# Output norm's scale pass moved to GpSimd, scores finished in their own iteration, weights put on the rows, first table sent before the self terms

**Profile.** One profiled execution on the slowest core, in us unless ns is written; L12 is line 12 of the kernel. 1 busy time (PEld: TensorE's weight loads), 2 busy tenths in 40 slices (PEclk: granted clock), 3 DMA queues, 4 the chain that ended last, 5 costly groups with the idle time before them and its releaser, 6 DMA issues.

```text
span 16969.9 us, 229741 instructions
## 1 busy us (share of the span) xinstructions
PE 11370.0 (67%) x49229; PEld 7779.8 (46%) x49230; DVE 9502.1 (56%) x26798; ACT 6183.2 (36%) x12956; POOL 9134.2 (54%) x9349
## 2 busy tenths in 40 slices
PE   6999996777777777777777777533333455555675
PEld 4666664444444444444444444322222333333454
DVE  3322225777777777777777777523322433333786
ACT  1111113666666666666666666200000011111000
POOL 5666663555555555555555555366666566666000
PEclk9999998888898888888888898655555555555555
DMA  4555554333333333333333333111111111111111
GB/s 133 175 172 174 173 172 132 106 105 104 106 109 106 106 108 105 106 107 105 104 108 105 106 108 105 42 23 23 23 23 23 37 46 46 46 46 45 53 49 41
DMA packets 903508, 1530.65 MB, mean 90 GB/s; under 512 B 190915, under 2 KB 511460, under 8 KB 901797
## 3 DMA queue, kind: packets, MB, share of 16 engines
q1 hardware_dynamic: 590788, 885.95, 15.7%
q0 software_dynamic: 312672, 644.17, 14.0%
HBM read 1134.45 MB, written 394.93 MB: 90 GB/s over the span
## 4 chain that ended last, share of the span: by engine, by line
PE 28%; ACT 19%; issue 15%; another core or an unknown queue 10%; DVE 9%; POOL 8%; DMA 4%; DVEq 2%; POOLq 2%; SPq 1%; ACTq 1%
ACT arena L827 10%; POOL arena L1173 8%; PE psum L967 6%; PE psum L956 4%; DVE acc L431 3%; PE psum L1030 3%; PE psum L1019 3%; PE psum L1043 3%; DMA arena<-table,idx_blk 3%; PE psum L1010 3%; ACT arena L833 2%; PE psum L1002 2%; PE psum L1032 2%; ACT arena L842 2%
## 5 line engine op out<-in xcount | busy, mean ns | idle before, releaser
L1173 POOL DMA_INDIRECT arena<-table,idx_blk x6464 | 6329.4, 979 | 2727.3 <-issue 1946.5
L431 DVE TENSOR_TENSOR acc<-acc,psum 64x128 f32 (+2 forms) x6464 | 2040.8, 316 | 3270.2 <-remote 1680.0
L956 PE MATMUL psum<-arena 128*64 128x128 f32 x6464 | 1563.1, 422 | 1596.7 <-DVE arena L424 910.5
L827 ACT ACTIVATE arena<-arena 128x128 f32<-128x128 f32 x6464 | 2616.1, 490 | 14.6 <-DVE arena L642 14.6
L1220 POOL TENSOR_TENSOR arena<-arena,mb 128x1024 f32<-128x1024 f32 x404 | 953.6, 2360 | 2859.3 <-DVE arena L650 2848.6
L956 PEld LDWEIGHTS psum<-arena 128*64 128x64 f32 x6464 | 1247.5, 221 | 2013.7 <-issue 1383.7
L577 DVE SCALAR_TENSOR_TENSOR arena<-psum,cols,arena 128x512 f32<-128x512 f32 x1616 | 1207.9, 747 | 1371.9 <-ACT arena L833 986.2
L1173 POOL DMA_INDIRECT arena<-table1q,idx_dst x1616 | 1670.7, 1034 | 499.0 <-issue 499.0
L1010 PE MATMUL psum<-arena,wvu 128*128 128x512 f32 x3232 | 1860.8, 661 | 0.0
L967 PE MATMUL psum<-ke,arena 64*128 64x256 f32 x3232 | 1526.3, 651 | 173.0 <-DMA arena<-in_edge_t 141.1
L1030 PEld LDWEIGHTS psum<-head_ones,arena 128*128 128x128 f32 x6464 | 878.4, 206 | 1503.4 <-issue 1098.1
(11 more groups left out here) (170 smaller groups left out, 14983.8 us busy)
## 6 DMA issues: line engine op xcount, KB each, us to landing
kept_keys<-arena SPq DMA_DIRECT2D x404, 512.0 KB
arena<-kept_keys SPq DMA_DIRECT2D x404, 512.0 KB
arena<-in_edge_t SPq DMA_DIRECT2D x808, 128.0 KB
kept_hot<-arena SPq DMA_DIRECT2D x404, 256.0 KB
arena<-table,idx_blk POOLq DMA_INDIRECT x6464
arena<-kept_hot SPq DMA_DIRECT2D x404, 256.0 KB
kept_rows<-arena SPq DMA_DIRECT2D x404, 132.0 KB
arena<-kept_rows SPq DMA_DIRECT2D x404, 132.0 KB, 2.1
```

What stands on the lines that cost most here:

```text
L431: V.tensor_tensor(at_, at_, sums, ALU.add).then_inc(added, 1)
L827: A.activation(to, at_, ACT.Identity, bias=shift[z][:, n:n + 1], scale=rstd[z][:, n:n + 1]).then_inc(normed, 1)
L956: last = M.matmul(psum[0:D, z, t * WIN:(t + 1) * WIN], rows[s][:, t, :], onehot[z][:, t, :], start=True, stop=True)
L1173: K.indirect_dma_start(out=dst[:, t, :], out_offset=None, in_=table, in_offset=bass.IndirectOffsetOnAxis(ap=idx[:, t:t + 1], axis=0)).then ...
```

**Timings so far.**

| what | value |
| --- | --- |
| median of 3 runs | 16950.45 us |
| the profiled execution: its time, its span | 16971.67 us, 16969.9 us |
| PE, DVE, ACT, POOL busy | 67%, 56%, 36%, 54% of the span |
| set-up, 0 to 176 us | DVE busy 93.69 us |
| layer 0, 176 to 2768 us | PE busy 2328.45 of 2592 us, granted clock 0.99 |
| layer 2, 10750 to 13336 us | POOL busy 1614.98 of 2586 us, granted clock 0.54 |

**Reference program.**

```python
# layer 0: normalised sum over edges
out = segment_sum((x @ W)[src] * norm[:, None], dst)
# layer 1, for each of 4 heads ("edge network")
alpha = concat([K_v[dst] * K_v[src], K_v[dst] * K_E]) * scale
gate  = sigmoid(ln(alpha, ln_g, ln_b))
m     = (concat([V_v[src], V_E]) @ Wu + bu) * gate
m     = leaky(ln(m @ Wm + bm, mln_g, mln_b))     # the output norm
head  = segment_sum(m, dst)
# layer 2
out = segment_sum(relu(x[src] @ W + b), dst)
# layer 3: attention by cosine
e   = beta * sum(nh[src] * nh[dst], -1)          # scoring
p   = exp(e - segment_max(e, dst)[dst])
out = segment_sum(x[src] * p, dst) / segment_sum(p, dst)   # weighing
```

**Modification.** In the edge network, the product of the output with its inverse root leaves VectorE; GpSimd does it just before it adds the bias, as soon as the small steps of that iteration are done, and VectorE waits for an older one of these products before it writes the roots again. In scoring, TensorE takes the dot products of a group in the iteration that transposes it, and VectorE scales the sums at once. In weighing, VectorE multiplies the rows (64 features and a one) by the scores in one instruction; the one-hot matrices of layer 0 are loaded from DRAM beside the rows, into four buffers, and the sums have four PSUM banks where they had two. The table of layer 0 is stored before the self terms are computed.

```diff
--- before.py
+++ after.py
@@ -181,7 +181,6 @@
 
         top[0] = 0
         onehot = [view(G * WIN, [G, WIN]) for _ in range(2)]
-        rows = [view(G * D, [G, D]) for _ in range(U)]
         rows3 = [view(G * ROW3, [G, ROW3]) for _ in range(U)]
         edge0 = [view(G * P, [G, P], (D, P)) for _ in range(2)]
         keys0 = [view(G * H * D, [G * H * D]) for _ in range(2)]
@@ -196,11 +195,15 @@
         pen = view(T + 1, [T + 1])
         fwd = view(T, [T])
         seg = view(T, [T])
+        kept_hots = onehot + picked
+        weighted = [fwd[:, s * G * SUM3:(s + 1) * G * SUM3].rearrange("p (t n) -> p t n", t=G) for s in range(U)]
         eq = view(T, [T])
         ends = view(8, [8])
         ids_b = view(2 * P, [2 * P])
         max_b = view(2 * P, [2 * P])
         scr_b = view(2 * P, [2 * P])
+        assert top[0] >= NP + NC * D
+        rows = [view(G * D, [G, D]) for _ in range(U)]
         assert top[0] <= ARENA
 
         top[0] = 2 * G * WIN
@@ -620,6 +623,7 @@
                 root, var = rstd[z], variance[z]
                 if now[2]:
                     dve.wait_ge(normed, Q * (i - 1))
+                after(dve, chain2, i - 4)
                 small_step(V.tensor_tensor(d2, st[:, :, 1], st[:, :, 4], ALU.subtract))
                 small_step(V.tensor_tensor(sm, st[:, :, 1], st[:, :, 4], ALU.add))
                 small_step(V.scalar_tensor_tensor(m2, st[:, :, 2], P * EPS1, st[:, :, 5], ALU.add, ALU.add))
@@ -646,9 +650,6 @@
                     gate_m(2)
                 if inside or i + 1 < NG:
                     product(k + (s + 1) // U, (s + 1) % U)
-                if now[3]:
-                    V.tensor_tensor(y[odd], o_sb[odd], root[:, Q:2 * Q].unsqueeze(2).to_broadcast([P, Q, D]),
-                                    ALU.mult).then_inc(chain2, 1)
                 add(0)
                 add(1)
                 if now[1]:
@@ -706,19 +707,13 @@
                 dve.wait_ge(a_dots, g + 1)
                 V.tensor_tensor(picked[z], psum[:, 2 + z, :].rearrange("p (t w) -> p t w", t=G), onehot[z],
                                 ALU.mult).then_inc(a_pick, 1)
-                if inside or g >= 1:
-                    after(dve, a_red, g)
-                    scale_score(g - 1, (s - 1) % U)
                 dve.wait_ge(a_pick, g + 1)
                 after(dve, a_score, g - 1)
                 V.tensor_reduce(e_raw[z], picked[z], AX, ALU.add).then_inc(a_red, 1)
-
-            def scale_score(g, s):
+                dve.wait_ge(a_red, g + 1)
                 V.tensor_tensor(score[:, bass.ds(g * G, G)].unsqueeze(2), e_raw[s % 2].unsqueeze(2),
                                 rows3[s][:, :, SUM3:ROW3], ALU.mult).then_inc(a_score, 1)
             steps(dve, score_step, NG, U)
-            dve.wait_ge(a_red, NG)
-            scale_score(NG - 1, U - 1)
             dve.wait_ge(a_score, NG)
             link(V.tensor_scalar(score, score, beta3[:, 0:1], None, ALU.mult), mark="scores")
 
@@ -760,14 +755,17 @@
                              psum[0:SUM3, s, t * WIN:(t + 1) * WIN])
 
             def weigh(g, k, s, inside):
-                after(dve, b_sums, g - 1)
-                for t in range(G):
-                    V.tensor_scalar(onehot[s % 2][:, t, :], iota_f[:, :], rel[:, bass.ds(g * G + t, 1)],
-                                    score[:, bass.ds(g * G + t, 1)], ALU.is_equal, ALU.mult).then_inc(b_hot, 1)
-                if inside or g >= 1:
-                    add3(g - 1, (s + 1) % 2)
+
+                after(dve, b_sums, g - U + 1)
+                dve.wait_ge(b_in[s], 32 * (k + 1))
+                V.tensor_tensor(weighted[s], rows3[s][:, :, 0:SUM3],
+                                score[:, bass.ds(g * G, G)].unsqueeze(2).to_broadcast([P, G, SUM3]),
+                                ALU.mult).then_inc(b_hot, 1)
+                if inside or g >= 2:
+                    add3(g - 2, (s + 2) % U)
             steps(dve, weigh, NG, U)
-            add3(NG - 1, 1)
+            add3(NG - 2, (NG - 2) % U)
+            add3(NG - 1, (NG - 1) % U)
             dve.wait_ge(b_added, T)
 
 
@@ -1117,10 +1115,8 @@
 
             def score_step(g, k, s, inside):
                 turn3(g, k, s)
-                if inside or g >= 1:
-                    dots3(g - 1, (s + 1) % 2)
+                dots3(g, s % 2)
             steps(pe, score_step, NG, U)
-            dots3(NG - 1, 1)
 
             dve_done("scores")
             for c, n in enumerate(TC):
@@ -1135,13 +1131,12 @@
 
 
             def weigh(g, k, s, inside):
-                pe.wait_ge(b_in[s], 16 * (k + 1))
-                pe.wait_ge(b_hot, G * (g + 1))
-                after(pe, b_added, G * (g - 1))
+                pe.wait_ge(b_in[s], 32 * (k + 1))
+                pe.wait_ge(b_hot, g + 1)
+                after(pe, b_added, G * (g - U + 1))
                 for t in range(G):
-                    last = M.matmul(psum[0:SUM3, s % 2, t * WIN:(t + 1) * WIN], rows3[s][:, t, 0:SUM3],
-                                    onehot[s % 2][:, t, :],
-                                    start=True, stop=True)
+                    last = M.matmul(psum[0:SUM3, s, t * WIN:(t + 1) * WIN], weighted[s][:, t, :],
+                                    kept_hots[s][:, t, :], start=True, stop=True)
                 last.then_inc(b_sums, 1)
             steps(pe, weigh, NG, U)
             pe.wait_ge(b_added, T)
@@ -1207,7 +1202,6 @@
                     after(pool, p.sums, g - U + 1)
                     gather(rows[s], table, idx, p.rows_in[s])
                 blocks(body, p.rows_in, p.idx)
-            pool.wait_ge(dve_step, marks["t0"])
             pool.wait_ge(t0_out, 16)
             plain(p0, table0)
 
@@ -1216,6 +1210,10 @@
             def affine(g, z):
 
                 y4 = y[z].rearrange("p (j t h) d -> p j t (h d)", j=2, t=G)
+                pool.wait_ge(chain1, CH * (g + 4))
+                after(pool, msg_ready, g - 1)
+                K.tensor_tensor(y[z], o_sb[z], rstd[1 - z][:, G * H:2 * G * H].unsqueeze(2).to_broadcast([P, G * H, D]),
+                                ALU.mult).then_inc(chain2, 1)
                 pool.wait_ge(chain2, C2 * (g + 1))
                 K.tensor_tensor(y4, y4, mb[:, :].rearrange("p (j n) -> p j n", j=2).unsqueeze(2).to_broadcast([P, 2, G, P]),
                                 ALU.add).then_inc(y_affine, 1)
@@ -1266,6 +1264,8 @@
 
             dve_done("dinv")
             sp.dma_start(dinv_flat.rearrange("(p c) -> p c", c=NC), dn[:, :]).then_inc(dinv_out, 16)
+            dve_done(f"table0{NB - 1}")
+            sp.dma_start(table0.rearrange("(p c) d -> p c d", c=NC), xa).then_inc(t0_out, 16)
             sp.wait_ge(dinv_out, 16)
             sp.dma_start(dinv_cols, dinv_flat.rearrange("(o n) -> o n", o=1).to_broadcast([D, NP])
                          ).then_inc(dinv_in, 16)
@@ -1275,7 +1275,6 @@
                              ).then_inc(bm_in, 16)
 
             dve_done("t0")
-            sp.dma_start(table0.rearrange("(p c) d -> p c d", c=NC), xa).then_inc(t0_out, 16)
 
             def whole_group(kept, g):
                 if isinstance(g, int):
@@ -1379,6 +1378,8 @@
                 after(sp, b_sums, g - U + 1)
                 sp.dma_start(rows3[s].rearrange("p t n -> p (t n)"),
                              whole_group(kept_rows, g)
+                             ).then_inc(b_in[s], 16)
+                sp.dma_start(kept_hots[s].rearrange("p t w -> p (t w)"), whole_group(kept_hot, g)
                              ).then_inc(b_in[s], 16)
             steps(sp, fetch, NG, U)
```

**After the run.** Slower: a run takes 2.7% more time than it did.

The kernel after takes 17362.83 us, the median of 10 runs (17305.75 to 17449.06), beside 16937.22 us of the kernel before in the same series: a ratio of 1.0268 (95% interval 1.0237 to 1.0299). It is slower by 2.7%. The two profiled executions differ by 419.9 us (spans 16969.9 and 17389.8), and the stages share that out as follows. A stage is measured from the start of its first to the start of its last instruction of one kind: the last pass of the messages on VectorE, the product that picks the scores, the instruction that weighs.

What follows compares the result with a forecast made beforehand. VectorE was taken to set weighing, gathers to pace scoring, and no engine to be full in the edge network. 16950 - 283 (weighing) - 40 (edge network) - 10 (start) gave about 16620 us, range 16420 to 16800.

Steps and rivals of the forecast that it cites:

- three gains: Savings forecast for the whole kernel: 283 us in weighing, 40 in the edge network, about 10 at the start.
- Weighing: Weighing stage, 1123 us, set by VectorE: four one-hot instructions a group become one product; 840 us expected, 283 saved.
- a margin of 40: In weighing, waiting added because VectorE (about 800 us) and TensorE (796) come out level, giving 840 us.
- The forecast's 185: In weighing, loads of 256 KB a group beside 132, about 185 GB/s, which four buffers should hide.
- Earlier table: Start of the kernel: storing the table of layer 0 earlier saves about 10 us.
- Edge network: Edge network, 7982 us, no engine full: moving the product to GpSimd saves 0.1 us a group, 40 us.
- strongest danger: Edge network: GpSimd's passes slow VectorE's or delay the sums, 1 us a group, 404 us, near 17060; slower 0.05.
- Scoring: Scoring stage: goes at the pace of the gathers, GpSimd busy 1616 of 2364 us; saving 0.

**Why the prediction was wrong.**

The forecast was 16620 us from three gains; the kernel took 17362.83 us, outside the range and on the other side.

- **Weighing, forecast 283 us saved: right in kind, too large.** VectorE did set that stage, and four one-hot instructions became one product. Measured, the stage went from 1114.4 to 919.5 us, 195 saved. The product of 260 elements took 431 ns, not the 310 scaled from a longer one, which is 49 us over 404 groups, and VectorE stood idle 304 of 925 us, where 219 and a margin of 40 were allowed. Loading the one-hot matrices was hidden, as forecast: no idle time of the stage ends with a transfer, at 172 GB/s. (The forecast's 185 are 191 by its own sum, as a KB there is 1024 bytes.) TensorE's clock rose from 0.50 to 0.76, but 311 us of its idle time end with VectorE's product, so VectorE still leads.
- **Earlier table, forecast 10 us: measured 8.**
- **Edge network, forecast 40 us saved: the step that failed.** It said that GpSimd had idle time to pay with, that VectorE's scale pass was off the chain of waits, and that so little would change. The stage grew from 7939.6 to 8424.2 us. GpSimd did have the time, but the moment at which its work ends mattered: the bias pass no longer waited for VectorE, so the next round of eight gathers began 6.59 us after VectorE's small steps, not 7.98. During such a round, from about 5 to 11.7 us after its start, TensorE's completion signals arrive late (over 0.5 us after the matmul's modelled end), most of them at its end. The earlier round caught the transposes of the second head, which a sigmoid and a gate wait for: their signals were late in 55 of 307 recorded groups before and in 147 of 305 after. Groups of over 22.5 us, where the median is 19, rose from 50 to 155 of 403. One run shows the cause by itself: the kernel before with three quarters of GpSimd's bias pass left out, so with less work, no overlap of the passes and an earlier round, took 17284.75 us in place of 16949.14, and its edge network 8273.9 us with 141 such groups. And with the round cut in two by one wait, the kernel after took 16016.95 us, its edge network 7084.1 us with none. TensorE's lower clock (0.88 to 0.83) is read as a result of these waits: in a long group that was looked at it fell after TensorE had stood idle for 3.81 us. How much it adds to the loss was not tried.
- **What the prediction named as its strongest danger** was that GpSimd's passes slow VectorE's or delay the sums, 1 us a group, 404 us. The size came near by luck, 1.2 us a group. The overlap is real (VectorE's product of keys and queries from 2.28 to 3.20 us), but it isn't the main cause. It may be part of the rest: with the round cut in two, the scale pass on VectorE made the edge network 6915.6 us and on GpSimd 7084.1, so 168 of the 509 us that the move costs with whole rounds stay with it. Which mechanism these 168 us have is open.
- **Scoring, forecast 0: 137 us lost.** This step failed too. The argument was that gathers set the pace, which held only while nothing else was in the chain. Before, TensorE took the dot products of a group one iteration after its transposes. In one iteration, TensorE waits for ScalarE's copy (523 us of its idle time), which waits for TensorE's signal, and GpSimd, which needs the scores for its buffers, waited 286 us for them, where it had waited 15. Signals over 0.5 us late went from 10 of 627 recorded ones to 264 of 617 there. With scoring put back (in the run that also had the scale pass back) the stage took 2360.2 us again. That the late signals are what made the shorter skew dear is argued from the trace; no run took them away in this stage.

So the main cause of the slower kernel is the earlier round of gathers in the edge network, which put TensorE's late signals on the chain of waits. Why the signals are late is not known.

**What to carry to other kernels.**

An engine with idle time isn't free to take work: ask what its next work is, when that now starts, and what else that disturbs. Here one wait that moved GpSimd's round of gathers gave back 731 us and one that broke it 1346, where the whole change had cost 426. When an engine waits and the profile names a releaser that can't be it, or none, compare the recorded semaphore updates with the ends of the instructions that make them, and look at what they line up with. And look at the spread of a loop's periods, not only the mean: the median group became faster while the kernel became slower.

**What the runs showed of the hardware.**

- TensorE's completion signals came late while GpSimd issued rounds of indirect gathers: in the edge network of the kernel after up to 7.5 us after the modelled end of the matmul, in its scoring up to 13.3. Those of VectorE, ScalarE and GpSimd were not (2 of 18863, by 0.56 us at most). In weighing, where GpSimd gathers nothing, none of TensorE's was over 0.5 us late in either kernel. Gathers alone don't do it: in scoring of the kernel before GpSimd gathers throughout, and only 10 of 627 were late. Whether TensorE itself stands still or only its signals are kept can't be told: in one group five signals arrived within 0.28 us, while the modelled durations of those products sum to more, but the ends are modelled.
- Breaking the round after four gathers cut the late signals from 28% to 15% with the scale pass on GpSimd, and left 7% with it on VectorE. What in the gathers holds the signals was not looked into.
- A two-input pass on GpSimd and a two-input product on VectorE delay each other: where GpSimd's scale pass of 1.90 us began 0.51 us ahead of the product, the product took 3.54 us, not 2.28, and GpSimd's bias pass behind it 4.29, not 2.36, as if the three ran one after another. In the run with the round cut in two the product took up to 4.61 us.
